# Two large cross attentions: one row of maxima, all adds of probabilities on GpSimd, another order of two shared bank groups

## The chip, the cores and the metric

The kernel runs on one core of one Trainium2 chip. The metric is the device time of one launch in microseconds (us), as the median of several runs. One launch computes the whole four-layer block for two batch items, one after the other.

## The reference

The block has four layers, each a cross attention and a feed-forward part, both added to x through a tanh gate. x is 1024 tokens by 256 features for each of two batch items; the context has 77 tokens. The change touches the attentions of layers 1 and 2, where keys and values come from the 1024 tokens of x and the 77 of the context together:

```python
# layer 1 (8 heads of 64), layer 2 (16 heads of 64); q, k, v are projections of x and of the context
sim = einsum('bhid,bhjd->bhij', q * dim_head ** -0.5, k)   # 1024 queries, 1101 keys
attn = softmax(sim)                                         # over the keys
out = einsum('bhij,bhjd->bhid', attn, v)                    # then the output projection, added to x
```

In layer 2 the roles of x and context are named the other way round and a layer norm follows; what the inner part computes is the same. Layers 0 and 3 attend to the 77 context tokens only and aren't touched.

## The kernel before, in words

`latent_attention` is called for layer 1 (`heads=8`, 4 pairs of heads) and for layer 2 (`heads=16`, 8 pairs). Everything is done in pairs of heads; a pair has two halves of 512 queries each, numbered g. The keys are cut in nine chunks of 128 (the last holds the 77 context tokens and a pad), so a half has nine chunks and a pair 18, numbered s. Each pair runs nine steps (`STEPS`), two chunks a step, in one loop `for n in range(pairs)` for each engine (TensorE from L1437, ScalarE L1658, VectorE L1780, GpSimd L1262). The order within a step is written out by hand on each engine, and semaphores join them. What counts here:

- **Scores and probabilities.** `scores` (L1363) makes a chunk of transposed scores for both heads in PA or PB: three products of rounded high and low parts (the float32r kind) and a fourth that subtracts the row maximum, with `max_rows` MR as its moving side and ones as weights. ScalarE's `exp` (L1640, L1642) writes the probabilities to one of six tiles PR. `values` (L1378) multiplies them with V in bank OB. A tile of PR is free again when its value product and its add are done.
- **The maxima.** They are computed a half ahead: `max_scores` (L1328; L1335 for the context keys) makes scores with queries on the partitions in the two banks PT and PV together (PTV), `max_part` (VectorE, L1715, L1717) reduces them to a part, nine parts a half. There is one such tile at a time, so the next matmul waits for the reduction. `MAX_AT` says at which places of which step the tiles stand; `max_group` and `max_parts` read it. `max_all` (L1724) takes the minimum of the (negated) parts, L1729 rounds it into column 0 of a spread tile NMS and L1731 writes the rest into column 1; `max_rows` (L1346) transposes NMS into bank PJ, and ScalarE's `rows_copy` (L1612) rounds it to MR. With ones as weights the fourth product sums both rows.
- **The sums.** The nine probability tiles of a half are added elementwise: GpSimd's `pool_add` (L1219) does the first six adds, VectorE's `dve_add` (L1738, L1741) the last two, the last over the 78 partitions that it has. `row_sums` (L1385) then sums over partitions into PJ, `invert` (L1749) takes the reciprocals in two pieces, GpSimd's `out_norm` (L1227) multiplies, ScalarE's `out_hi` (L1624) and GpSimd's `out_lo` (L1233) split the result, `project_out` (L207 to L209) projects it in PJ, in two pieces, and `add_out` (L1760) adds it to the destination.
- **The next pair.** Its keys and queries are projected in steps 0 to 2, through PTV (and PJ for the context keys), its weights split by GpSimd (`split_qk`, `split_wo`). Every second pair shares a V tile for two pairs, projected in five pieces through PJ by `project_v` and copied by `v_copy`.
- **Two shared bank groups.** PTV carries the maximum tiles and the projections of keys and queries. PJ carries context keys, rows of maxima, row sums, V pieces and output projections; each user waits for the reader of the one before.
- **Queues.** GpSimd's order in a pair is: (V weights), adds 1 to 4 of the first half, norm of the half before, add 5, its low part, add 6, splits of weights, adds 1 to 5 of the second half, norm of the first, add 6, its low part. SP only loads weights, behind the splits that free their tiles.

Before the loop, one tile of the second half's maxima is made, the rows of the first are transposed, and a second tile follows.

## Time and profile before

| | us |
|---|---|
| median of 3 runs | 3313.96 |
| lowest, highest | 3310.28, 3315.29 |
| the profiled execution | 3308.15 |
| its span, first to last instruction | 3306.2 |
| TensorE, VectorE, GpSimd, ScalarE busy in it | 2453.3, 1986.4, 1382.1, 1060.1 |
| the inner part of layer 1's attention, first batch item | 347 to some 600 |
| the inner part of layer 2's, first batch item | 862 to some 1350 |
| mean granted TensorE clock, share of full | 0.873 |

The profile is of one execution. PE is TensorE's matmul, PEld its weight load, DVE VectorE, ACT ScalarE, POOL GpSimd, SP SyncE. A row of a timeline has start, duration, engine, line, operation, output and inputs with their shapes, how often, and in brackets the idle time ahead and what ended it; "issue" stands where the profile names no releaser. Matmuls overlap, so an x8 row is eight of them in one piece. The second batch item runs the same program and looks alike, from 1978 and 2494 us on.

### The profile page before, as it was taken

The numbers are of one execution on the slowest core, as the hardware profiler recorded it, in microseconds if no ns is written. First come the engines' busy times: TensorE is split into PE (matmuls) and PEld (weight loads), VectorE is DVE, ScalarE is ACT, GpSimd is POOL, SyncE is SP. The second block draws the span as 40 slices with busy tenths as digits, with TensorE's granted clock in tenths as the row PEclk, the third lists the DMA queues.
The fourth block names the chain that finished last, engine by engine and source line by source line (L and its number), as shares of the span: only waits on it lengthen the run. The fifth ranks groups of instructions, "written<-read, shape, count | busy, mean of one in ns | idle before, by whom it ended". The sixth has DMA issues, their size and how long they took to land.

```text
span 3306.2 us, 39139 instructions
## 1 busy us (share of the span) xinstructions
PE 2453.3 (74%) x14552; PEld 1722.0 (52%) x14558; DVE 1986.4 (60%) x3091; ACT 1060.1 (32%) x1638; POOL 1382.1 (42%) x836
## 2 busy tenths in 40 slices
PE   2765898596799999547637559986968999984575
PEld 2653454486555555247537435545854555542464
DVE  4467566455566666565645665655555666666465
ACT  1222334122333343243512223331223334433234
POOL 2422556321465665415134125562224656562240
PEclk9677899698899999779857779997988999996788
DMA  3001000210000000000120010002100000000001
GB/s 97 16 1 29 7 2 2 77 39 6 20 7 7 11 2 3 10 10 14 36 78 2 0 29 7 4 1 77 39 15 12 9 10 6 3 2 10 10 21 40
DMA packets 100144, 63.77 MB, mean 19 GB/s; under 512 B 21086, under 2 KB 99192, under 8 KB 99704
## 3 DMA queue, kind: packets, MB, share of 16 engines
q1 hardware_dynamic: 99960, 61.34, 6.6%
q8 instruction: 112, 1.84, 0.2%
q14 instruction: 72, 0.59, 0.1%
HBM read 59.23 MB, written 2.10 MB: 19 GB/s over the span
## 4 chain that ended last, share of the span: by engine, by line
PE 55%; DVE 28%; issue 7%; ACT 5%; POOL 2%; POOLq 1%; DMA 1%; SPq 1%; DVEq 0%; ACTq 0%; PEldq 0%
PE PA L1378 8%; DVE neg_max_parts L1715 5%; PE PTV L1328 4%; PE PA L1363 4%; PE PTV L207 4%; PE PB L1363 4%; PE PTV L208 4%; PE PTV L209 4%; PE PA L207 3%; PE PB L207 3%; PE PA L208 3%; PE PA L209 3%; DVE inv_sums L1749 3%; PE PB L209 2%; PE PB L208 2%
## 5 line engine op out<-in xcount | busy, mean ns | idle before, releaser
L1219 POOL TENSOR_TENSOR p_sum<-p_sum,p 128x1024 f32<-128x1024 f32 x240 | 585.0, 2438 | 215.8 <-ACT p L1640 202.6
L1715 DVE TENSOR_REDUCE neg_max_parts<-PTV 128x2 f32<-128x1024 f32 x384 | 467.7, 1218 | 304.2 <-PE PTV L1328 304.2
L1378 PE MATMUL PA<-p,v 128*64 128x512 f32 (+1 forms) x1728 | 428.0, 611 | 6.3 <-ACT o_raw L1618 6.3
L1640 ACT ACTIVATE p<-PA 128x1024 f32<-128x1024 f32 x192 | 197.2, 1027 | 536.8 <-PE PA L1363 536.8
L1219 POOL TENSOR_TENSOR p_sum<-p,p 128x1024 f32<-128x1024 f32 x48 | 131.9, 2748 | 317.5 <-ACT p L1640 317.5
L1328 PE MATMUL PTV<-k_hi,q_hi 64*128 64x512 f32 x768 | 187.6, 484 | 84.6 <-DVE neg_max_parts L1715 80.6
L408 PE MATMUL PA<-ident,XN 128*128 128x128 f32 x168 | 39.3, 424 | 256.3 <-DVE XN L354 256.3
L1640 ACT ACTIVATE p<-PB 128x1024 f32<-128x1024 f32 x192 | 196.3, 1022 | 3.7 <-PE PB L1363 3.7
L1328 PEld LDWEIGHTS PTV<-k_hi,q_hi 64*128 64x128 f32 x768 | 75.3, 191 | 233.4 <-DVE neg_max_parts L1715 130.1
L1378 PEld LDWEIGHTS PA<-p,v 128*64 128x64 f32 (+1 forms) x1728 | 104.0, 137 | 168.8 <-issue 114.9
L1749 DVE RECIPROCAL inv_sums<-PB 128x256 f32<-128x256 f32 x96 | 166.7, 1743 | 34.0 <-PE PB L1385 34.0
L408 PEld LDWEIGHTS PA<-ident,XN 128*128 128x128 f32 x168 | 33.9, 226 | 259.4 <-issue 135.1
L1050 POOL TENSOR_SCALAR experts_hi<-experts_raw 128x3072 fp32r<-128x3072 f32 x10 | 27.7, 2774 | 238.5 <-PE PTV L209 139.9
L393 ACT ACTIVATE XN<-X,nmr,rstd 128x256 f32<-128x256 f32 x64 | 33.2, 589 | 282.6 <-DVE nmr L298 270.5
L2085 ACT ACTIVATE expert_tanh<-PA 128x512 f32<-128x512 f32 x64 | 38.3, 598 | 256.0 <-PE PA L209 147.0
L2103 DVE SCALAR_TENSOR_TENSOR expert_gate<-expert_tanh,PA 128x512 f32<-128x512 f32 x64 | 44.0, 688 | 124.4 <-ACT expert_tanh L2085 124.4
L207 PE MATMUL PB<-wo_hi,o_hi 128*128 128x256 f32 x192 | 69.0, 359 | 59.8 <-issue 38.4
L805 POOL TENSOR_TENSOR scores<-scores,row_max 128x1232 f32<-128x1232 f32 x32 | 72.1, 2253 | 91.1 <-DVE row_max L767 91.1
L1227 POOL TENSOR_TENSOR o_norm<-o_raw,inv_sums 128x512 f32<-128x512 f32 x48 | 61.4, 1278 | 111.5 <-DVE inv_sums L1749 111.5
L207 PE MATMUL PA<-scores_w_hi,XTh 128*128 128x390 f32 (+1 forms) x192 | 74.6, 389 | 42.0 <-DVE scores L760 19.8
L207 PE MATMUL PA<-experts_hi,XTh 128*128 128x512 f32 x192 | 78.7, 410 | 33.5 <-DVEq L194 29.3
L1760 DVE SCALAR_TENSOR_TENSOR attn_out<-PB,attn_out 128x512 f32<-128x512 f32 x64 | 43.8, 684 | 90.0 <-PE PB L209 90.0
(509 smaller groups left out, 7329.3 us busy)
## 6 DMA issues: line engine op xcount, KB each, us to landing
experts_raw<-in_L_ffn_w_dram SPq DMA_DIRECT2D x48, 256.0 KB, 4.2
experts_raw<-in_L_ffn_w_dram SPq DMA_DIRECT2D x12, 512.0 KB, 6.3
qk_raw<-in_L_xattn_Wq_dram SPq DMA_DIRECT2D x24, 128.0 KB, 2.3
X<-in_x_dram SPq DMA_DIRECT2D x2, 1024.0 KB, 7.5
prep_raw<-in_L_xattn_Wk_dram SPq DMA_DIRECT2D x16, 128.0 KB, 2.3
prep_raw<-in_L_xattn_Wv_dram SPq DMA_DIRECT2D x16, 128.0 KB, 2.4
prep_raw<-in_L_xattn_WqT_dram SPq DMA_DIRECT2D x16, 128.0 KB, 2.4
prep_raw<-in_L_xattn_Wo_dram SPq DMA_DIRECT2D x16, 128.0 KB, 2.5
```

Source lines behind the costliest of these rows:

```text
L207: pe.matmul(acc, lh, rh, start=first, stop=False)
L208: pe.matmul(acc, ll, rh, start=False, stop=False)
L209: return pe.matmul(acc, lh, rl, start=False, stop=last)
L408: ins = pe.transpose(BANKS[q][:, i * P:(i + 1) * P], XN[:, 4 * h + i, c * P:(c + 1) * P], ident[:])
L805: pool.tensor_tensor(s_, s_, mx[:, i % 2, :].unsqueeze(2).broadcast_to([P, HEADS, J]), ALU.subtract).then_inc(sub_done, 1)
L1219: pool.tensor_tensor(PS[g % 2][:], first, PR[s % R][:], ALU.add).then_inc(add_p, 1)
L1328: ins = pe.matmul(PTV[:, hd * HALF:(hd + 1) * HALF], QH[q][ROWS[hd], t * P:(t + 1) * P], KH[q][ROWS[hd], kh * HALF:(kh + 1) * HALF], start ...
L1363: ins = pe.matmul(SP_[s % 2][0:z - a, hd * HALF:(hd + 1) * HALF], ones_r[ROWS[hd], 0:z - a] if lhs is None else lhs[ROWS[hd], a:z], rhs[RO ...
L1378: ins = pe.matmul(OB[ROWS[hd], :], V[n // 2 % 2][0:kk, c, (n % 2) * P + hd * DH:(n % 2) * P + (hd + 1) * DH], PR[s % R][0:kk, hd, :], star ...
L1640: act.activation(PR[s % R][:], src, ACT.Exp).then_inc(ex, 1)
L1715: dve.tensor_reduce(NMX[g % 2][:, i % 2, :, i // 2], both, AX.X, ALU.max, negate=True).then_inc(m_red, 1)
L1749: dve.reciprocal(RI[:, part_], PJ[:, part_]).then_inc(inv, 1)
```

## The change

- `max_all` writes the minimum straight into column 0 of the spread tile. The rounding cast and the subtraction are gone, column 1 stays zero, and MR gets one rounded row instead of a rounded row and its rest. Its wait for the transposes of the tile before moves to the minimum.
- All eight adds of a half are GpSimd's. Adds 7 and 8 of the first half stand in front of the splits of weights, those of the second half at the start of the next pair, in front of V's weights. `exp` and `row_sums` wait for GpSimd's count alone.
- Three maximum tiles are made before the loop instead of two (`AHEAD`), step 1 has one less and step 8 one more, behind the value products.
- The row sums of the half before stand behind the second tile of step 2; those of the first half in step 6 in front of the value products. The reciprocals move with them.
- The pieces of V are made in another order and at other steps (`V_FIRST`, `V_TILES`): the context piece in step 0 of every second pair, one piece in step 5 and one in step 7 instead of 5, 6 and 8.
- In step 3 ScalarE's high part of the output stands behind the second exponential instead of between the two.

The diff, cut to its core (indentation shortened):

```diff
     ROWS = [slice(0, DH), slice(DH, P)]
-    POOL_ADDS, DVE_ADDS = 6, 2
+    POOL_ADDS = KC - 1
...
-    MAX_AT = [((2,), (3,), ()), ((), (4,), (5,)), ((6,), (7,), ()), ((), (8,), ()), ((9,), (10,), (11,)),
-              ((12,), (13,), ()), ((14,), (15,), ()), ((16,), (17,), ()), ((18,), (19,), ())]
+    MAX_AT = [((3,), (4,), ()), ((), (5,), ()), ((6,), (7,), ()), ((), (8,), ()), ((9,), (10,), (11,)),
+              ((12,), (13,), ()), ((14,), (15,), ()), ((16,), (17,), ()), ((18,), (19,), (20,))]
+    AHEAD = 3
+    V_FIRST = [0, 3]
+    V_TILES = [(0, 1), (2, 3), (TT,), (4, 5), (6, 7)]
...
         NMX = [sb(f"neg_max_parts{k}_{h}", [P, 3, 2, QT]) for h in range(2)]
-        NM = sb(f"neg_max{k}", [P, 2, QT])
...
     m_ps, m_red = signal(st + "_max_scores"), signal(st + "_max_part")
-    nm_min, nm_hi, nm_lo = signal(st + "_max"), signal(st + "_max_hi"), signal(st + "_max_lo")
+    nm_min = signal(st + "_max")
...
     pv_ps, o_sb = signal(st + "_pv"), signal(st + "_out_copied")
-    add_p, add_d = signal(st + "_sum_pool"), signal(st + "_sum_dve")
+    add_p = signal(st + "_sum")
...
             first = PS[g % 2][:]
-        pool.tensor_tensor(PS[g % 2][:], first, PR[s % R][:], ALU.add).then_inc(add_p, 1)
+        if i < KC - 1:
+            pool.tensor_tensor(PS[g % 2][:], first, PR[s % R][:], ALU.add).then_inc(add_p, 1)
+        else:
+            pool.tensor_tensor(PS[g % 2][0:JP], first[0:JP], PR[s % R][0:JP], ALU.add).then_inc(add_p, 1)
...
             g = 2 * n
+            if n:
+                pool_add(pool, g - 1, 7)
+                pool_add(pool, g - 1, 8)
...
             pool_add(pool, g, 6)
+            pool_add(pool, g, 7)
+            pool_add(pool, g, 8)
...
             out_lo(pool, g)
+        pool_add(pool, halves - 1, 7)
+        pool_add(pool, halves - 1, 8)
...
     def project_v(pe, m, i, bank):
-        for t in ((2 * i, 2 * i + 1) if i < 4 else (TT,)):
+        for t in V_TILES[i]:
...
     def max_rows(pe, g):
-        pe.wait_ge(nm_lo, g + 1)
+        pe.wait_ge(nm_min, g + 1)
...
     def row_sums(pe, g):
-        pe.wait_ge(add_d, DVE_ADDS * (g + 1))
+        pe.wait_ge(add_p, POOL_ADDS * (g + 1))
...
         max_rows(pe, 0)
-        max_scores(pe, 1, 1)
+        for i in range(1, AHEAD):
+            max_scores(pe, 1, i)
...
             build = n + 1 < pairs
-            vg, vi = n // 2 + 1, 2 * (n % 2)
+            vg, vi = n // 2 + 1, n % 2
...
                 project_k(pe, n + 1, 1, PV)
+            if vbuild and vi:
+                pe.wait_ge(x_add, 2 * (g - 2) + 2)
+                project_v(pe, vg, 2, PJ)
...
             if build:
-                if n:
+                if vbuild and vi:
+                    pe.wait_ge(v_sb, 5 * vg + 3)
+                elif n:
...
             values(pe, s + 1)
-            max_group(pe, n, 1, 2)
...
+            max_group(pe, n, 2, 0)
+            scores(pe, s + 4)
+            scores(pe, s + 5)
+            max_group(pe, n, 2, 1)
...
                 row_sums(pe, g - 1)
...
-            max_group(pe, n, 2, 0)
-            scores(pe, s + 4)
-            scores(pe, s + 5)
-            max_group(pe, n, 2, 1)
...
                 pe.wait_ge(vw_lo, n_v * (vg + 1))
-                project_v(pe, vg, vi, PJ)
+                project_v(pe, vg, V_FIRST[vi], PJ)
...
             if vbuild:
-                pe.wait_ge(v_sb, 5 * vg + vi + 1)
-                project_v(pe, vg, vi + 1, PJ)
-            values(pe, s + 10)
-            values(pe, s + 11)
-            if vbuild:
-                pe.wait_ge(v_sb, 5 * vg + vi + 2)
+                pe.wait_ge(v_sb, 5 * vg + V_FIRST[vi] + 1)
...
             row_sums(pe, g)
+            values(pe, s + 10)
+            values(pe, s + 11)
...
             values(pe, s + 13)
+            pe.wait_ge(inv, 2 * (g + 1))
+            if vbuild:
+                project_v(pe, vg, V_FIRST[vi] + 1, PJ)
...
             max_group(pe, n, 8, 1)
-            pe.wait_ge(inv, 2 * (g + 1))
+            if vbuild:
+                pe.wait_ge(v_sb, 5 * vg + V_FIRST[vi] + 2)
...
             values(pe, s + 15)
+            max_group(pe, n, 8, 2)
...
                 pe.wait_ge(mr, g + 3)
-            if vbuild and vi:
-                project_v(pe, vg, 4, PJ)
-                pe.wait_ge(v_sb, 5 * (vg + 1))
...
     def v_copy(act, m, i, bank):
         act.wait_ge(v_ps, 5 * m + i + 1)
-        if i < 4:
-            act.activation(V[m % 2][:, 2 * i:2 * i + 2, :].rearrange("p c e -> p (c e)"), bank, ACT.Copy
+        if V_TILES[i][0] < TT:
+            t = V_TILES[i][0]
+            act.activation(V[m % 2][:, t:t + 2, :].rearrange("p c e -> p (c e)"), bank, ACT.Copy
...
             g_, c_ = (s - R) // 9, (s - R) % 9
-            if c_ <= POOL_ADDS:
-                act.wait_ge(add_p, POOL_ADDS * g_ + max(1, c_))
-            else:
-                act.wait_ge(add_d, DVE_ADDS * g_ + c_ - POOL_ADDS)
+            act.wait_ge(add_p, POOL_ADDS * g_ + max(1, c_))
...
             build = n + 1 < pairs
-            vg, vi = n // 2 + 1, 2 * (n % 2)
+            vg, vi = n // 2 + 1, n % 2
...
                 exp(act, s + 2 * j)
-                if j == 3 and n:
-                    out_hi(act, g - 1)
...
                         k_hi(act, n + 1, 1, PV)
+                    if vbuild and vi:
+                        v_copy(act, vg, 2, PJ)
...
                 if j == 3:
+                    if n:
+                        out_hi(act, g - 1)
...
                     if vbuild:
-                        v_copy(act, vg, vi, PJ)
-                if j == 6 and vbuild:
-                    v_copy(act, vg, vi + 1, PJ)
+                        v_copy(act, vg, V_FIRST[vi], PJ)
+                if j == 7 and vbuild:
+                    v_copy(act, vg, V_FIRST[vi] + 1, PJ)
...
                     rows_copy(act, g + 2)
-                if j == 8 and vbuild and vi:
-                    v_copy(act, vg, 4, PJ)
...
     def max_all(dve, g):
...
         if g:
-            dve.wait_ge(nm_lo, g)
-        dve.tensor_reduce(NM[:], NMX[g % 2][:, :, :, :].rearrange("p k h t -> p h t k"), AX.X, ALU.min
+            dve.wait_ge(nm_ps, g)
+        dve.tensor_reduce(NMSv[:, :, :, 0], NMX[g % 2][:, :, :, :].rearrange("p k h t -> p h t k"), AX.X, ALU.min
                           ).then_inc(nm_min, 1)
-        dve.wait_ge(nm_min, g + 1)
-        if g:
-            dve.wait_ge(nm_ps, g)
-        dve.tensor_copy(NMSv[:, :, :, 0].bitcast(F32R), NM[:]).then_inc(nm_hi, 1)
-        dve.wait_ge(nm_hi, g + 1)
-        dve.tensor_tensor(NMSv[:, :, :, 1], NM[:], NMSv[:, :, :, 0], ALU.subtract).then_inc(nm_lo, 1)
...
-    def dve_add(dve, g, i):
-        s = 9 * g + POOL_ADDS + 1 + i
-        dve.wait_ge(ex, s + 1)
-        if i == 0:
-            dve.wait_ge(add_p, POOL_ADDS * (g + 1))
-            dve.tensor_tensor(PS[g % 2][:], PS[g % 2][:], PR[s % R][:], ALU.add).then_inc(add_d, 1)
-        else:
-            dve.wait_ge(add_d, DVE_ADDS * g + 1)
-            dve.tensor_tensor(PS[g % 2][0:JP], PS[g % 2][0:JP], PR[s % R][0:JP], ALU.add).then_inc(add_d, 1)
...
         max_all(dve, 0)
-        max_part(dve, 1, 0)
-        max_part(dve, 1, 1)
+        for i in range(AHEAD):
+            max_part(dve, 1, i)
...
             max_parts(dve, n, 0, 0)
-            if n:
-                dve_add(dve, g - 1, 1)
...
                 k_lo(dve, n + 1, 2, PJ)
-            max_parts(dve, n, 1, 2)
             max_parts(dve, n, 2, 0)
+            max_parts(dve, n, 2, 1)
...
                 invert(dve, g - 1, 0)
-            max_parts(dve, n, 2, 1)
-            if n:
...
             max_parts(dve, n, 5, 0)
-            dve_add(dve, g, 0)
             max_parts(dve, n, 5, 1)
-            dve_add(dve, g, 1)
...
             max_parts(dve, n, 6, 1)
...
+            invert(dve, g, 0)
             max_parts(dve, n, 7, 0)
-            invert(dve, g, 0)
+            invert(dve, g, 1)
...
                 max_all(dve, g + 2)
-            invert(dve, g, 1)
...
             max_parts(dve, n, 8, 1)
+            max_parts(dve, n, 8, 2)
             add_out(dve, g, 0)
-            dve_add(dve, g + 1, 0)
         add_out(dve, halves - 2, 1)
-        dve_add(dve, halves - 1, 1)
```

## Rows read from the trace of the kernel before

**Rows 1.** The page: busy time by engine; the chain that ended last, by engine.
```profile
PE 2453.3 (74%) x14552; PEld 1722.0 (52%) x14558; DVE 1986.4 (60%) x3091; ACT 1060.1 (32%) x1638; POOL 1382.1 (42%) x836
...
PE 55%; DVE 28%; issue 7%; ACT 5%; POOL 2%; POOLq 1%; DMA 1%; SPq 1%; DVEq 0%; ACTq 0%; PEldq 0%
```

**Rows 2.** Busy time by stretch (stretch, length, engines, granted clock): layer 2, one pair.
```profile
862.00:1330.00 468.00, 428.68 (x2718) 250.59 (x2716) 301.05 (x296) 183.04 (x226) 280.59 (x159) 0.99 0.02 6
...
2651.00:2714.70 63.70, 58.75 (x376) 34.42 (x374) 41.69 (x43) 25.00 (x31) 38.30 (x23) 1.00 0.03 7
```

**Rows 3.** TensorE's waits (total us, times, longest): 347 to 578, then 862 to 1330.
```profile
PE PTV L1328 <- DVE neg_max_parts L1715: 11.9, 14, 1.5
PE PB L1346 <- DVE neg_max_spread L1731: 7.8, 4, 2.5
PE PB L207 <- issue: 1.8, 2, 0.9
...
PE PTV L1328 <- DVE neg_max_parts L1715: 19.2, 31, 1.4
PE PB L1346 <- DVE neg_max_spread L1731: 11.2, 7, 1.8
PE PB L207 <- issue: 3.6, 4, 0.9
PE PB L207 <- ACT v L1608: 1.4, 3, 0.5
```

**Rows 4.** Timeline of a steady pair of layer 2, where TensorE waits.
```profile
2651.25 2.22 DVE L1731 TENSOR_TENSOR neg_max_spread<-neg_max,neg_max_spread 128x8 f32<-128x8 f32 x1
...
2653.61 0.63 PE L1346 MATMUL PB<-ident,neg_max_spread 128*128 128x128 f32 x4 [1.79 <-DVE neg_max_spread L1731]
...
2661.29 0.49 PE L1328 MATMUL PTV<-k_hi,q_hi 64*128 64x512 f32 x2 [0.42 <-DVE neg_max_parts L1715]
...
2682.27 0.50 PE L1328 MATMUL PTV<-k_hi,q_hi 64*128 64x512 f32 x2 [0.62 <-DVE neg_max_parts L1715]
...
2686.14 0.36 PE L207 MATMUL PB<-wo_hi,o_hi 128*128 128x256 f32 x1 [0.91 <-issue]
...
2688.74 0.40 PE L1363 MATMUL PB<-q_hi,k_lo 64*128 64x512 f32 x2
...
2688.97 0.40 PE L1363 MATMUL PB<-max_rows,ones_rounded 64*128 64x512 f32 x2
...
2690.13 0.50 PE L1328 MATMUL PTV<-k_hi,q_hi 64*128 64x512 f32 x2 [0.77 <-DVE neg_max_parts L1715]
...
2703.10 0.50 PE L1328 MATMUL PTV<-k_hi,q_hi 64*128 64x512 f32 x2 [0.32 <-DVE neg_max_parts L1715]
```

**Rows 5.** Groups of VectorE over the span (count, busy us, mean ns, idle before).
```profile
L1715 DVE TENSOR_REDUCE neg_max_parts<-PTV 128x2 f32<-128x1024 f32 x384 | 467.7, 1218 | 304.2 <-PE PTV L1328 304.2
L1749 DVE RECIPROCAL inv_sums<-PB 128x256 f32<-128x256 f32 x96 | 166.7, 1743 | 34.0 <-PE PB L1385 34.0
...
L1738 DVE TENSOR_TENSOR p_sum<-p_sum,p 128x1024 f32<-128x1024 f32 x48 | 58.3, 1215 | 0.0
...
L1731 DVE TENSOR_TENSOR neg_max_spread<-neg_max,neg_max_spread 128x8 f32<-128x8 f32 x48 | 45.9, 957 | 1.6
...
L1724 DVE TENSOR_REDUCE neg_max<-neg_max_parts 128x8 f32<-128x24 f32 x48 | 8.7, 181 | 2.0
```

**Rows 6.** Timeline of the same pair: GpSimd's first add of each half.
```profile
2663.85 2.56 POOL L1219 TENSOR_TENSOR p_sum<-p,p 128x1024 f32<-128x1024 f32 x1 [6.84 <-ACT p L1640]
...
2690.51 2.93 POOL L1219 TENSOR_TENSOR p_sum<-p,p 128x1024 f32<-128x1024 f32 x1 [4.47 <-ACT p L1640]
```

**Rows 7.** Timeline of layer 1's last pair: four adds, and TensorE behind GpSimd.
```profile
571.22 9.96 POOL L1219 TENSOR_TENSOR p_sum<-p_sum,p 128x1024 f32<-128x1024 f32 x4
...
585.99 0.58 PE L207 MATMUL PB<-wo_hi,o_hi 128*128 128x256 f32 x1 [2.81 <-POOL o_lo L1233]
```

**Rows 8.** Timeline of layer 1's start: the last tile before the loop, the first in it.
```profile
345.35 0.80 PE L1328 MATMUL PTV<-k_hi,q_hi 64*128 64x512 f32 x2 [0.28 <-DVE neg_max_parts L1715]
...
347.56 0.80 PE L1328 MATMUL PTV<-k_hi,q_hi 64*128 64x512 f32 x2 [1.41 <-DVE neg_max_parts L1715]
```

## The prediction

> **What bounds the kernel now.** I read the page's busy shares and its chain first. TensorE is busy for three quarters of the span and holds 55% of the chain, VectorE 28%, GpSimd 2% [rows 1]. Then the busy time by stretch, for one attention's inner part and for one steady pair of heads. In the pair TensorE is busy 58.75 of 63.70 us at a granted clock of 1.00 (its 2.4 GHz level), while VectorE and GpSimd have 22 and 25 us free [rows 2]. So the pair lasts as long as TensorE's work plus TensorE's waits, and nobody else fills it. Third, what TensorE waits for: in layer 2's stretch mostly two things of VectorE's, 19.2 us for the reductions that free the two banks of the maximum pass (PTV) and 11.2 us for the tile of maxima; layer 1's stretch shows the same pair of causes with 11.9 and 7.8 us [rows 3]. Fourth, the timeline of one pair, to see at which place of the order each wait stands [rows 4]: 1.79 us before the transposes of the maxima, 0.42 behind the output projection, 0.62 and 0.77 at the pair's end where the two reciprocals or the add stand between two reductions, 0.91 before the output projection (shown as "issue"; GpSimd's low part of the output has just ended), 0.32 behind the row sums. The change touches all of these but the 0.42.
>
> **One row of maxima.** Before, the minimum is followed by a cast and a subtraction, then the transposes. The reduction over the parts takes 0.18 us, the subtraction 0.96 on average for 8 elements a partition [rows 5], and 2.22 in the steady pair, where the transposes wait for it [rows 4]. It reads two tensors in SBUF while GpSimd adds, and I read its length as standing until GpSimd's instruction ends. The change keeps only the reduction and lets it write into the tile. In the pair shown the subtraction starts at 2651.25, behind minimum and cast; TensorE's work ahead of the transposes ends at 2653.61 - 1.79 = 2651.82. The minimum alone is ready over 0.6 us before that, so the whole wait goes: 7.8 us in layer 1, 11.2 in layer 2 [rows 3]. ScalarE's copy of the rows, the next thing, lies beside the next scores' first three products.
>
> **The adds.** Per pair four adds leave VectorE (two of 1.22 us [rows 5], two over 78 partitions) and come to GpSimd, where an add costs 2.49 (9.96 for four in a row [rows 7]). They are queued ahead of the splits of weights and of the next half's first add. GpSimd waits 6.84 us before the first add of one half and 4.47 before that of the other [rows 6]; two adds are 5.0. The first gap covers them; the second falls 0.5 short, but the next exponentials leave it room again at once. The row sums wait for the eighth add; they are asked for two steps or more later. Price on the path: nothing. If this cover were gone, what stands behind the adds on GpSimd (the output's norm and low part, then the output projection on TensorE) would come later by up to 5.0 us a half.
>
> The Trainium skill speaks against this part: its GPSIMD Engine Reference, section "Engine selection", says to put elementwise adds on VectorE because GpSimd is about twice as slow with two inputs. This trace agrees with the ratio (2.49 against 1.22, [rows 5, 7]). By that rule, as an estimate with the rows' durations, 4 x 1.27 = 5.1 us more of engine time come to each of 24 pairs, 122 us, and the kernel would get slower; the rival on GpSimd below is how that would have to happen here.
>
> **The order.** The reciprocals (1.74 us each [rows 5]) now stand one step apart or behind both reductions, the row sums come before two value products instead of behind, the second projection of values moves behind the reciprocals, and the tile added in step 8 fills the place before the output projection. I go through the steps with the durations above. Row sums of the first half at the end of scores 6; reduction, reciprocal, reduction, reciprocal, last part and minimum then follow on VectorE, at most 3 x 1.22 + 2 x 1.74 + 0.18 = 7.3 us [rows 5], while TensorE has a step and a half of work up to the next tile, 1.5 x 58.75 / 9 = 9.8 us [rows 2]. At the pair's end no reciprocal and no add stands between two reductions: no 0.62 and no 0.77. The row sums come before a projection and two value products, about half a step or 3 us earlier, and so do norm and low part of the output: no 0.91. Row sums behind the second tile of step 2: no 0.32. Left of the waits for reductions stay, per batch item, 0.42 per middle pair (2 in layer 1, 6 in layer 2), and two waits of 1.4 in the start and the first pair, where two tiles follow each other with no work between (the kind shown in [rows 8]): 11.9 - 0.8 - 2.8 = 8.3 us go in layer 1, 19.2 - 2.5 - 2.8 = 13.9 in layer 2. With them go 1.8 and 3.6 + 1.4 before projections [rows 3]. Removed in all: 7.8 + 8.3 + 1.8 = 17.9 and 11.2 + 13.9 + 5.0 = 30.1.
>
> What the order adds. (a) A new wait: the tile added in step 8 stands just before the output projection, and the next pair's first tile follows it; that is the place of the 0.42 today, so 0.42 for each pair but the last, 1.3 and 2.9. (b) The start now computes a third tile ahead before the first scores: 347.56 - 345.35 = 2.2 us [rows 8] in each. (c) The last pair has no projections and GpSimd runs there without a pause (four adds in 9.96) until the output projection, which already waits 2.81 for it [rows 7]. What TensorE saves earlier in this pair it loses here. I take 1.0 for it, because GpSimd's adds no longer overlap VectorE's; in layer 1 the stretch holds that pair's wait for the tile of maxima, the longest one of 2.5 [rows 3], so -1.5 there and +1.0 in layer 2, where it lies outside. (d) A wait costs more than its row: tiles that follow start 0.23 apart, the one behind the 0.77 wait starts 1.16 after its predecessor [rows 4], 0.16 more. Behind longer products it is less, so I take 0.12 for a net 11 and 28 waits, 1.3 and 3.3.
>
> **The sum.** Layer 1: 17.9 - 1.3 - 2.2 - 1.5 + 1.3 = 14.2. Layer 2: 30.1 - 2.9 - 2.2 + 1.0 + 3.3 = 29.3. Two batch items: 87 us. Bounds: at most the new wait is nothing, the last pair gives its 2.5 on top and the start's third tile hides, 2 x (1.3 + 2.9 + 4.4 + 2.5) = 22 more; at least the last pair gives nothing, the surcharge is nothing and each pair keeps one 0.77: 2 x (2 + 4.6 + 10 x 0.77) = 29 less, with the three and seven pairs before the last. The profiled execution took 3308.15 us, its span of 3306.2 and 2 us around it, and lies 5.8 below the median of the runs shown, 3313.96. So 3221 for such a one and 3227 as a median, 3205 to 3256 by the bounds. About 0.2% (7 us) is what a measurement can tell from no change.
>
> **Rivals.** *VectorE stays the limit at the pair's end.* The second projection of values and the transposes now wait for both reciprocals. If VectorE comes one reciprocal late, TensorE stands 1.74 in each of 24 pairs, 42 us back: 3269. For it: from row sums to minimum its queue is seven instructions without a gap. Against it: 9.8 - 7.3 = 2.5 us of slack above. 0.15.
>
> *The minimum, written straight into the tile, waits for GpSimd as the subtraction did.* Then the 5.3 + 11.2 per batch item stay: 3260. Against it: the same reduction takes 0.18 as a mean over 48 [rows 5], which leaves no room for a stall, though GpSimd is busy for 60% of a pair [rows 2]; only its output's place and stride are new. Beside this, the GPSIMD Engine Reference of the Trainium skill, "Key points", names as contending those VectorE instructions with two SBUF inputs or in a two-port mode; by that rule the rival is out if a reduction runs in neither. 0.06.
>
> *GpSimd becomes the limit (slower than before).* Place: after the last adds of a half, in front of the next half's first add, where the second gap is already 0.5 short of two adds. If GpSimd does not catch up, the output's low part, then the output projection and the exponentials that need a free probability tile come late; two of the four adds then lie on the path: 24 x 5.0 = 120 us against 87 saved, 3347. It decides when the first add starts more than about 5 us late. Against it: GpSimd's 38.3 us of a pair become 48.3, of some 59. 0.05.
>
> *The change doesn't do what it says*: the waits only move to the next reduction, since all tiles still pass one pair of banks: 3314. The number of tiles is unchanged, but VectorE has 4 x 1.22 + 2 x 0.96 = 6.8 us less to do in a pair [rows 5]. 0.02.
>
> *More than the sum* (waits inside merged products that no row shows): 3200. 0.04.
>
> **How the numbers follow.** The forecast has what is left, 0.68. The range 3205 to 3272 takes in the bounds and the first two rivals, and leaves out the last three, 0.11, and some tail. Faster 0.93, same 0.02, slower 0.05.
>
> **What would show it.** No wait of the transposes (L1346) longer than 0.2 us outside the first or last pair; the minimum still at 0.18; a steady pair of 59 to 60 us instead of 63.7; TensorE's waits for reductions at 0.4 twice a pair; GpSimd busy near 48 us of it and its first add of the second half with a small wait before it; in the last pair a wait of 4 to 5 us for the output's low part. Wrong would be a minimum above 0.5 us, waits of TensorE on reciprocals, or row sums that wait for GpSimd.

## The result, and the profile after

Timed beside the kernel before, the changed kernel takes 3208.72 us (median of 4 runs, 3207.16 to 3212.04) against 3313.4 (4 runs, 3310.28 to 3315.29): a ratio of 0.9686, 95% interval 0.967 to 0.9703, 104.7 us less. The forecast was 3227 with a range from 3205 to 3272. The profiled execution took 3207.41 us with a span of 3205.7.

The page after, its busy times and its chain by engine (answering to [rows 1]):

```profile
PE 2440.0 (76%) x14558; PEld 1726.8 (54%) x14558; DVE 1797.5 (56%) x2899; ACT 1058.3 (33%) x1638; POOL 1575.9 (49%) x932
...
PE 65%; DVE 19%; ACT 5%; issue 5%; POOL 3%; POOLq 1%; DMA 1%; SPq 1%; DVEq 0%; ACTq 0%; PEldq 0%
```

TensorE has the same work; its share of the chain rose from 55% to 65%, and VectorE's fell by nine points. Busy time by stretch, layer 2 and then two neighbouring pairs of it (answering to [rows 2]):

```profile
845.00:1277.00 432.00, 420.23 (x2714) 250.73 (x2716) 241.66 (x238) 182.22 (x226) 334.44 (x186) 0.99 0.02 7
1050.35:1109.10 58.75, 57.91 (x378) 34.60 (x376) 33.33 (x33) 24.88 (x31) 48.12 (x29) 1.00 0.03 8
1109.10:1168.50 59.40, 58.52 (x384) 35.24 (x382) 33.33 (x33) 25.28 (x32) 46.27 (x27) 1.00 0.03 7
```

A pair lasts 58.75 to 59.4 us instead of 63.7, of which TensorE is free 0.84 to 0.88; GpSimd rose to 46 to 48. TensorE's waits in layer 1 (347 to 558) and layer 2 (845 to 1277), answering to [rows 3]:

```profile
PE PTV L1340 <- DVE neg_max_parts L1729: 6.5, 9, 1.4
PE PA L1390 <- ACT o_raw L1635: 1.6, 2, 0.8
PE PTV L207 <- DVE neg_max_parts L1729: 1.4, 1, 1.4
...
PE PTV L1340 <- DVE neg_max_parts L1729: 9.6, 16, 1.4
PE PTV L207 <- DVE neg_max_parts L1729: 1.4, 1, 1.4
PE PA L1390 <- ACT o_raw L1635: 0.8, 1, 0.8
```

There is no row for the transposes (now L1358) and none of "issue" ahead of a projection. The two waits left in a pair, from its timeline, and GpSimd's first add of the second half, right behind the weights' splits (answering to [rows 4] and [rows 6]):

```profile
1058.97 0.50 PE L1340 MATMUL PTV<-k_hi,q_hi 64*128 64x512 f32 x2 [0.42 <-DVE neg_max_parts L1729]
...
1061.83 0.72 POOL L1188 TENSOR_TENSOR qk_lo<-qk_raw,qk_hi 128x256 fp32r<-128x256 f32 x1
1062.51 2.38 POOL L1222 TENSOR_TENSOR p_sum<-p,p 128x1024 f32<-128x1024 f32 x1
...
1083.77 0.51 PE L1340 MATMUL PTV<-k_hi,q_hi 64*128 64x512 f32 x2 [0.42 <-DVE neg_max_parts L1729]
```

The groups over the span (answering to [rows 5]): the minimum into the tile, and GpSimd's later adds:

```profile
L1738 DVE TENSOR_REDUCE neg_max_spread<-neg_max_parts 128x8 f32<-128x24 f32 x48 | 8.7, 182 | 2.0
...
L1222 POOL TENSOR_TENSOR p_sum<-p_sum,p 128x1024 f32<-128x1024 f32 x288 | 685.0, 2378 | 145.2 <-ACT p L1654 128.5
L1224 POOL TENSOR_TENSOR p_sum<-p_sum,p 78x1024 f32<-78x1024 f32 x48 | 114.2, 2379 | 9.1 <-ACT p L1656 2.2 <-POOL p_sum L1222 0.9
```

In layer 1's last pair TensorE stands behind the low part, 4.41 us instead of 2.81 (answering to [rows 7]):

```profile
568.75 0.39 PE L207 MATMUL PB<-wo_hi,o_hi 128*128 128x256 f32 x1 [4.41 <-POOL o_lo L1238]
```

To compare the whole, I cut each timeline at an attention's first maximum reduction, its first exponential and the end of its last `add_out`. Gaps are TensorE's idle times over 0.12 us between the first exponential and the end (taken from the timeline, so unnamed ones count; their number in brackets); the rest is covered (the last `add_out`, behind TensorE's last work, too). The first batch item (the second agrees within 0.2 us):

| us | layer 1 before | after | layer 2 before | after |
|---|---|---|---|---|
| whole attention | 279.8 | 261.6 | 535.8 | 500.0 |
| start, to the first exponential | 24.3 | 26.4 | 25.1 | 27.0 |
| gaps behind it | 35.1 (28) | 19.4 (13) | 49.9 (51) | 22.2 (21) |
| covered behind it | 220.4 | 215.8 | 460.8 | 450.8 |

Over both items that is 108 us less; the rest of the kernel, which the change doesn't touch, took some 8 us more in the profiled execution. Most of it lies between the two items (587.0 us instead of 583.8, at a mean granted clock of 0.73 instead of 0.75) and behind the last attention (297.8 instead of 294.4, 0.76 instead of 0.78). No run tests why.

### The profile page after: what moved, and what is told of

Its sections match the earlier page's. It is cut to its first block, busy times and chain, and to the rows that moved or that the text cites. A ratio compares the mean times of both kernels' runs of the same rounds, so it can differ in the third digit from the quotient of the medians.

```text
span 3205.7 us, 38989 instructions
## 1 busy us (share of the span) xinstructions
PE 2440.0 (76%) x14558; PEld 1726.8 (54%) x14558; DVE 1797.5 (56%) x2899; ACT 1058.3 (33%) x1638; POOL 1575.9 (49%) x932
## 4 chain that ended last, share of the span: by engine, by line
PE 65%; DVE 19%; ACT 5%; issue 5%; POOL 3%; POOLq 1%; DMA 1%; SPq 1%; DVEq 0%; ACTq 0%; PEldq 0%
PE PA L1390 11%; PE PA L1375 6%; PE PB L1375 6%; PE PTV L1340 5%; PE PTV L207 4%; PE PTV L208 4%; PE PTV L209 4%; PE PA L207 4%; PE PA L208 3%; PE PA L209 3%; DVE neg_max_parts L1729 3%; PE PB L207 3%; PE PB L209 2%; PE PB L208 2%; POOL p_sum L1222 2%
## 5 line engine op out<-in xcount | busy, mean ns | idle before, releaser
L1222 POOL TENSOR_TENSOR p_sum<-p_sum,p 128x1024 f32<-128x1024 f32 x288 | 685.0, 2378 | 145.2 <-ACT p L1654 128.5
L1222 POOL TENSOR_TENSOR p_sum<-p,p 128x1024 f32<-128x1024 f32 x48 | 113.8, 2372 | 92.6 <-ACT p L1654 92.4
L1050 POOL TENSOR_SCALAR experts_hi<-experts_raw 128x3072 fp32r<-128x3072 f32 x10 | 27.7, 2774 | 235.8 <-PE PTV L209 138.2
L1224 POOL TENSOR_TENSOR p_sum<-p_sum,p 78x1024 f32<-78x1024 f32 x48 | 114.2, 2379 | 9.1 <-ACT p L1656 2.2
L207 PE MATMUL PA<-experts_hi,XTh 128*128 128x512 f32 x192 | 78.2, 407 | 33.5 <-DVEq L194 29.3
```

The lines of the kernel that those rows point to most:

```text
L207: pe.matmul(acc, lh, rh, start=first, stop=False)
L1222: pool.tensor_tensor(PS[g % 2][:], first, PR[s % R][:], ALU.add).then_inc(add_p, 1)
L1224: pool.tensor_tensor(PS[g % 2][0:JP], first[0:JP], PR[s % R][0:JP], ALU.add).then_inc(add_p, 1)
```

## The experiments

Each is timed against the kernel before; what it saves or costs is the difference of medians, and two kernels of the study are told apart by their ratios' intervals.

**One row alone** (the kernel before, with the cast and the subtraction dropped; the waits between them are left out here):

```diff
-dve.tensor_reduce(NM[:], ..., ALU.min)
-dve.tensor_copy(NMSv[:, :, :, 0].bitcast(F32R), NM[:])
-dve.tensor_tensor(NMSv[:, :, :, 1], NM[:], NMSv[:, :, :, 0], ALU.subtract)
+dve.tensor_reduce(NMSv[:, :, :, 0], ..., ALU.min)
```

> Before, with the one row of maxima alone (cast and subtraction gone). My theory, the wait for the spread tile is on the path and nothing takes its place: its waits are 2 x (7.8 + 11.2) = 38 us, of which some 9 lie in last pairs and are lost to GpSimd again, plus 2 to 5 for the restart and for VectorE's shorter queue in step 7: 31 to 35 us faster than before, about 3280. Rival one, parts only pay together, because the order holds TensorE elsewhere: under 15 us. Rival two, the reduction into the tile waits for GpSimd: it takes over 0.5 us on average instead of 0.18, and nothing is gained.

Measured: 3245.21, ratio 0.9798 (0.9781 to 0.9814), 68.7 us saved, twice the expected. TensorE's waits in layer 2, 862 to 1320:

```profile
PE PTV L1327 <- DVE neg_max_parts L1714: 12.7, 22, 1.3
PE PB L207 <- issue: 3.7, 4, 0.9
```

The wait for the tile went, and besides 6.5 us of the waits for reductions. The trace of before shows why, at the pair's end, where I had put a wait of 0.62 down to the reciprocal. Four operations follow on VectorE, and TensorE waits at the end for the reduction:

```profile
2678.43 0.18 DVE L1724 TENSOR_REDUCE neg_max<-neg_max_parts 128x8 f32<-128x24 f32 x1
2678.64 0.62 DVE L1729 CAST neg_max_spread<-neg_max 128x8 fp32r<-128x8 f32 x1
...
2679.30 0.17 DVE L1731 TENSOR_TENSOR neg_max_spread<-neg_max,neg_max_spread 128x8 f32<-128x8 f32 x1
2679.39 1.75 DVE L1749 RECIPROCAL inv_sums<-PB 128x256 f32<-128x256 f32 x1
2681.05 1.16 DVE L1715 TENSOR_REDUCE neg_max_parts<-PTV 128x2 f32<-128x1024 f32 x1
```

The cast (0.62) and the subtraction (0.17) put the reciprocal off by 0.8 us, more than the wait. Without them the reciprocal alone still fits. So the row removes 1.79 + 0.62 = 2.4 us of a steady pair, by estimate 58 us in 24; the gaps of the timelines fell by 57.3 in all (10.8 and 10.7 in layer 1, 18.0 and 17.8 in layer 2). Another 9.5 us are covered time in the profiled execution.

**All adds on GpSimd alone.** `pool_add` 7 and 8 in place of `dve_add`, at the places of the change; the order and the two rows as before.

> Before, with all eight adds on GpSimd alone, order and two rows as they were. My theory: GpSimd's time lies beside TensorE's, and only the 0.77 us wait behind VectorE's add at the pair's end goes, with its restart about 0.95 in each of 20 pairs: 15 to 20 us faster, about 3295. Rival, the two times slower add is on the path: slower than before, up to 120 us. Rival two, the subtraction, which waits for GpSimd's instruction, meets a fuller GpSimd and gives part back: 0 to 10 us faster.

Measured: 3287.14, ratio 0.9932 (0.9907 to 0.9958), 26.8 us saved, more than the 15 to 20 expected; the prediction had priced this part at nothing. In layer 2, 862 to 1320, the waits for reductions fell from 19.2 us to 13.3, and the wait for the tile of maxima stayed (11.1 us, before 11.2), so the subtraction gave nothing back:

```profile
PE PTV L1338 <- DVE neg_max_parts L1722: 13.3, 23, 1.4
PE PB L1356 <- DVE neg_max_spread L1738: 11.1, 7, 1.8
```

**The order alone.** The maximum tiles' places, the start, the row sums, reciprocals and pieces of V as in the change; two rows and VectorE's adds kept.

> The changed kernel with two rows and with VectorE's two adds a half at their old places: the new order alone. My theory: the waits of 0.62, 0.91, 0.32 and 0.47 us go with 0.2 each for the restart, about 2.6 us in each of 20 pairs, minus 0.6 for the new wait and minus 2.2 at each of four starts: 30 to 40 us faster, about 3278. Rival, the order only pays when VectorE's adds are gone: under 15 us.

Measured: 3285.61, ratio 0.9916 (0.9899 to 0.9932), 28.4 us saved, just under the 30 to 40 expected. The waits in layer 2, 862 to 1320, show what it gave and what it cost beside [rows 3]:

```profile
PE PB L1349 <- DVE neg_max_spread L1739: 18.8, 8, 2.7
PE PTV L1331 <- DVE neg_max_parts L1723: 10.8, 22, 1.3
```

The waits for reductions fell from 19.2 to 10.8 and the "issue" ones are gone, but the wait for the tile of maxima grew from 11.2 to 18.8.

**The changed kernel with two rows** (the cast and the subtraction put back).

> The changed kernel with the two rows of maxima back. My theory: 31 to 35 us slower than the changed kernel, about 3242. If the subtraction meets GpSimd more often now, with its eight adds, up to 45 slower. Rival, parts overlap: under 20 slower.

Measured: 3272.44, ratio 0.9877 (0.9861 to 0.9894): 63.7 us of the 104.7 are lost, more than the 45 expected at most. One of its waits, with what VectorE and GpSimd do:

```profile
1066.53 1.27 POOL L1239 TENSOR_TENSOR o_lo<-o_norm,o_hi 128x512 fp32r<-128x512 f32 x1 [1.16 <-ACT o_hi L1642]
1066.56 0.18 DVE L1739 TENSOR_REDUCE neg_max<-neg_max_parts 128x8 f32<-128x24 f32 x1
1066.78 1.05 DVE L1744 CAST neg_max_spread<-neg_max 128x8 fp32r<-128x8 f32 x1
1067.75 4.86 POOL L1223 TENSOR_TENSOR p_sum<-p_sum,p 128x1024 f32<-128x1024 f32 x2
1067.86 2.26 DVE L1746 TENSOR_TENSOR neg_max_spread<-neg_max,neg_max_spread 128x8 f32<-128x8 f32 x1
...
1070.27 0.41 PE L1359 MATMUL PB<-ident,neg_max_spread 128*128 128x128 f32 x2 [2.72 <-DVE neg_max_spread L1746]
```

Compare the ends. The cast begins inside GpSimd's `out_lo` and ends with it (1067.83 against 1067.80). The subtraction begins as the next add does, and lasts about as long as one of the two adds of that row, until 1070.12. So the cast that was held brings the subtraction to the start of the next GpSimd instruction, and the subtraction lasts as long as a whole one. The minimum, started inside the same `out_lo`, takes its 0.18. The busy time of the stretches around that wait (the next to last three figures are granted clock, DMA share, GB/s) shows a second price:

```profile
1066.00:1070.00 4.00, 1.55 (x8) 0.29 (x4) 3.90 (x4) 0.45 (x1) 3.47 (x2) 1.00 0.00 0
1071.00:1076.00 5.00, 5.00 (x28) 3.40 (x30) 2.50 (x3) 2.66 (x3) 3.83 (x2) 0.66 0.01 3
1076.00:1080.00 4.00, 3.58 (x20) 1.73 (x18) 2.39 (x4) 0.00 (x0) 3.44 (x7) 1.00 0.10 33
```

Behind the wait TensorE is busy without a break and yet has a mean granted clock of 0.66, part of it at the 1.2 GHz level; 5 us at 0.66 are 1.7 us lost. From 862 to 1320 there are four such stretches here and one in the kernel before, whose wait is 1.8. In all, layer 2 is 26.0 us longer here than in the changed kernel: 16.7 of gaps and 9.4 of covered time.

**The cast alone held.** The changed kernel, with the minimum into a small tile and a cast into the transposed one, without the subtraction.

> The changed kernel, with the minimum written into a small tile first and then cast (one source, 8 elements) into the tile that is transposed; no subtraction, one row. Theory 'what cost time in the two-row scheme was that an 8-element cast and subtraction of VectorE wait for the end of GpSimd's running instruction, and the minimum does not': the cast takes 0.2 to 2.4 us instead of about 0.06, mean 1.0 to 1.2 with GpSimd busy 80% of the pair; of the 64 us that two rows cost on this kernel between a third and a half comes back: 3230 to 3245 us, and recorded TensorE waits for the spread tile of 0.3 to 1.5 us per pair. Rival 'only the subtraction (two sources in SBUF) waits': cast stays near 0.1 us and the time at 3209 to 3215.

Measured: 3204.43, ratio 0.9676 (0.9663 to 0.9689), no difference from the changed kernel. Its group over the span:

```profile
L1744 DVE CAST neg_max_spread<-neg_max 128x8 fp32r<-128x8 f32 x48 | 40.2, 837 | 1.7
```

TensorE's waits for it in layer 2, 845 to 1290:

```profile
PE PB L1359 <- DVE neg_max_spread L1744: 3.4, 7, 0.9
```

The mechanism was as expected, the cast takes 0.84 us as a mean and up to 2.0 where one that is not held takes 0.17; its price was not, since the transposes come nearly that much later anyway. So what costs the changed kernel with two rows its time is the subtraction behind the cast. In the kernel before, at the same place, the cast is not held, and the subtraction right behind it ([rows 4], 2.22 us) lasts until the end of the add that began just before it all the same:

```profile
2651.04 0.17 DVE L1729 CAST neg_max_spread<-neg_max 128x8 fp32r<-128x8 f32 x1
2651.09 2.35 POOL L1219 TENSOR_TENSOR p_sum<-p_sum,p 128x1024 f32<-128x1024 f32 x1
```

A held cast is thus one way for the subtraction to meet the start of an add, and not the only one. No run has the subtraction without the cast.

**Between the value products.** The changed kernel with two of its tiles moved in TensorE's order (so in step 4, likewise in step 8):

```diff
 values(pe, s + 6)
-values(pe, s + 7)
 max_group(pe, n, 4, 2)
+values(pe, s + 7)
```

> The changed kernel with the score tile of step 4 and that of step 8 moved between the two value products that stood ahead of them (TensorE's order alone; VectorE, ScalarE and GpSimd keep theirs). In the changed kernel's trace TensorE waits 0.42 us twice per pair at the following tile's reduction (for instance at 1058.97 and 1083.77), with the tile issued directly behind the previous work and only one project_out as cover. Theory 'the remaining gaps are tile waits that the order sets': both waits go, 12 pairs per layer, so 24 x 2 x 0.42 = 20 us less recorded gap, and up to 5 us more if the clock gate gives something back: 3184 to 3190 us. Rival 'the wait moves to the add_out that follows': 3205 to 3209, with a wait in project_out's second half of about 0.4 us in its place.

Measured: 3192.8, ratio 0.9635 (0.9622 to 0.9648), 16 us less than the changed kernel, some 3 short of the range expected (its 12 pairs are those of both layers). One pair of layer 2:

```profile
1046.50:1104.90 58.40, 58.40 (x380) 34.65 (x378) 33.63 (x34) 24.88 (x31) 48.41 (x29) 1.00 0.03 8
```

TensorE is busy all of it: both waits of 0.42 went, and the `add_out` rival is out. The kernel gained a little less than the waits' 20 us: from one pair's minimum to the next pair's it takes 58.7 and 58.1 us by turns, where the changed kernel takes 59.4 and 58.7, so 0.6 to 0.7 less and not 0.84.

**VectorE's two adds back**, on the changed kernel. The expectation names the wrong adds: it is the last two of each half, 7 and 8, that went back.

> The changed kernel with adds 2, 4, 6 and 8 of each half given back to VectorE, the row and the order kept. Theory 'the adds on VectorE stand ahead of the reductions that TensorE waits for': adding them alone saved 27 us on the kernel before; here the reductions have more slack from the order, so 12 to 27 us slower than the changed kernel: 3221 to 3236. Rival (the skill's rule that GpSimd is slower than VectorE for such adds, GPSIMD Engine Reference, Engine selection): 3209 or faster.

Measured: 3215.53, ratio 0.9711 (0.9698 to 0.9724), 7 us more than the changed kernel (each against the kernel before that was timed beside it). The intervals just overlap, so the times alone do not tell the two apart. The traces point the same way: the waits for reductions in layer 2, 845 to 1277, are 13.2 us instead of 9.6, and the attentions of the first batch item 0.9 and 5.5 us longer:

```profile
PE PTV L1330 <- DVE neg_max_parts L1722: 13.2, 23, 1.4
```

The adds' part is small once the row and the order are in.

**Row and adds together**, with the order of before.

> The kernel before with the one row and all adds on GpSimd, the order as before. Alone the row saved 68.7, the adds 26.8; row and order together 97.4, all three 104.7. If row and adds remove different waits: 95 us saved, 3218. If they share (the minimum's neighbours and the adds stand between the same reductions at the pair's end): 75 to 85 us saved, 3229 to 3239.

Measured: 3228.7, ratio 0.9745 (0.9731 to 0.9758), 84.4 us saved. With it all combinations are there:

| saved, us | | with the row |
|---|---|---|
| neither adds nor order | 0 | 68.7 |
| adds | 26.8 | 84.4 |
| order | 28.4 | 97.4 |
| adds and order | 41.5 | 104.7 |

The row gives 58 to 69 whatever stands beside it. The order gives 15 to 29. The adds give 27 alone and 7 as the last part: they take away operations that stand before the reductions, and by the waits above the other two parts give the reductions slack by other means. The order is itself a bundle (tiles, start, sums, pieces of V, ScalarE's high part) that no run takes apart.

**How much room GpSimd had.** One, then two more adds of 1024 elements per half behind its eighth, into a tile that nobody reads (in 44 of the 48 halves; the last of each attention has none).

> The changed kernel with one further add of 1024 elements a partition on GpSimd per half, behind its eighth add, into a tile that nobody reads; the result is the same. It asks how much room GpSimd had left. In the changed kernel's steady pair GpSimd is busy 46 to 48 of 59 us; before the second half's output norm its idle time is 0.15 + 0.27 + 0.34 us, and the low part ends at 1081.33 while the output product reads it at 1082.61: 1.3 us to spare. Theory 'GpSimd is near but not at the limit': of an add of 2.4 us one half's is absorbed (3.9 us idle there), the other's makes the low part 0.4 us late, 10 pairs x 2 layers' sets x 0.4 = 8, with a clock or restart cost up to 15: 3212 to 3224 us. Rival 'GpSimd is the limit already': 48 x 2.4 = 115 us, 3320. Rival 'plenty of room': 3208.

> As e9_extra1 with two such adds per half (4.9 us). GpSimd would be busy 57 of 59 us in a steady pair. By the same account the low part is 4.9 - 0.8 - 1.3 = 2.8 us late in the one half and up to 1 us in the other: 20 pairs x 2.8 to 3.8 = 56 to 76 us, 3265 to 3290 us, with TensorE waiting for o_lo. Rival 'plenty of room': under 3220.

Measured: 3211.11 (0.9694, 0.9679 to 0.9709), no difference, and 3256.38 (0.9821, 0.9803 to 0.9839), 48 us more. The added instruction took 1.89 us, not 2.4, since both its inputs are the same small tile. In the second, one pair's last adds, low part and output projection:

```profile
1093.83 2.38 POOL L1225 TENSOR_TENSOR p_sum<-p_sum,p 128x1024 f32<-128x1024 f32 x1
1096.16 1.27 POOL L1250 TENSOR_TENSOR o_lo<-o_norm,o_hi 128x512 fp32r<-128x512 f32 x1
...
1097.53 0.36 PE L207 MATMUL PB<-wo_hi,o_hi 128*128 128x256 f32 x1 [1.51 <-issue]
```

The row says "issue", but the projection starts 0.1 us behind the low part's end (1097.43), for which the program makes it wait: it waits for GpSimd. So there was room for one such instruction a half, 3.8 us a pair, and not for two. Both times are a little under what was expected.

**The end alone.** In the last pair adds 7 and 8 of the first half and 5 to 8 of the second are VectorE's, and GpSimd's norm and low part come two adds earlier; the count is split so that each engine has its own.

```diff
-for i in range(1, 6): pool_add(pool, g + 1, i)
+for i in range(1, before_norm + 1): pool_add(pool, g + 1, i)      # 5, in the last pair 3
 out_norm(pool, g)
-pool_add(pool, g + 1, 6)
+pool_add(pool, g + 1, before_lo)                                  # 6, in the last pair 4
 out_lo(pool, g)
```

> The changed kernel with the attention's end alone changed: in the last pair adds 7 and 8 of the first half and 5 to 8 of the second on VectorE, GpSimd's output norm and low part two adds earlier. The pass over the end in e8_best was 5.0 us (layer 2) and 6.8 us (layer 1) shorter than in the changed kernel, from the last minimum to the end; if the end does it alone, 2 x 5.0 + 2 x 6.8 = 24 us: 3183 to 3188 us. If part of that was the tiles between value products: 3188 to 3195.

Measured: 3179.88, ratio 0.9597 (0.9583 to 0.961), 29 us less than the changed kernel. From the last minimum to the end layer 1 now takes 42.6 us instead of 49.4, layer 2 42.4 instead of 47.3, and the wait of 4.41 has no row. Over both batch items the ends give 23 of the 29 us; in the profiled executions the other 5 lie outside the attentions, where nothing was changed.

**All of it.** End, start (two tiles ahead, the third in step 1 between two value products) and tiles between value products.

> The changed kernel with three things more: the two tiles between value products as in e5_between; the start of each attention with two tiles of the next half's maximum ahead of the first exponential instead of three; and at the end of each attention the last adds of the last two halves on VectorE, with GpSimd's output work earlier. Expected beside the changed kernel: 20 to 25 less from the tiles, 2 x (1.0 to 2.1) less from the start, 2 x 4 less from the wait of the last output product for its low part (4.4 and 3.9 us in the changed kernel's trace) and 0 to 8 from the final sum: 3172 to 3182 us. If starts and ends are bound by something else: no better than e5_between.

Measured: 3164.77, ratio 0.9556 (0.9543 to 0.9569), the fastest version, 44 us under the changed kernel and 7 under the range expected. The start is 24.3 and 24.8 us again instead of 26.4 and 27.0. In the attentions of the profiled executions the parts add up: 10.8 us from the tiles, 21.4 from the end and 8.6 from the starts, 41.4 with all three. TensorE's waits in layer 2 from 845 to 1270 are all that is left:

```profile
PE PTV L207 <- DVE neg_max_parts L1743: 1.4, 1, 1.4
PE PTV L1351 <- DVE neg_max_parts L1743: 0.9, 3, 0.3
PE PA L1401 <- ACT o_raw L1647: 0.8, 1, 0.8
```

## Why the prediction was right, and where it was not

The kernel got faster by the mechanism forecast, within the range, by 104.7 us instead of 87. By the prediction's own terms, for one batch item, from the table of the result:

| us | layer 1 forecast | measured | layer 2 forecast | measured |
|---|---|---|---|---|
| waits removed, less the new wait and the last pair's part | 15.1 | 15.7 | 28.2 | 27.7 |
| start | -2.2 | -2.1 | -2.2 | -1.9 |
| surcharge of a wait, clock | 1.3 | 4.6 | 3.3 | 10.0 |
| sum | 14.2 | 18.2 | 29.3 | 35.8 |

The measured time lies 18 us under the forecast and 4 above the range's lower end. Of the rivals, "more than the sum" (3200) is the one that came true in part: the extra time is covered time that no row of a wait shows.

- **The waits.** Right as a sum, within 0.6 us. The steady pair, the two 0.42 that stay, the transposes without a wait, GpSimd at 48 us and the wait of 4 to 5 us in the last pair (4.41) came as "What would show it" said. GpSimd's first add has no wait before it at all, where I had expected a small one.
- **The term that was mis-sized** is (d), "A wait costs more than its row": 1.3 and 3.3 us forecast, 4.6 and 10.0 measured. Part of the difference is the granted clock, for which the term had nothing. Behind the first exponential TensorE is at the 1.2 GHz level (a granted clock of 0.50) for 20.0 us before and 16.8 after in layer 1, and for 19.2 and 12.3 in layer 2. At half the clock that is worth at most half as much, 1.6 and 3.5 us gained. It leaves at least 3.0 and 6.5 us over 15 and 30 fewer gaps, so 0.2 us a wait or a little more, where I took 0.12. These are the stretches of layer 2 with the lower clock, in the kernel before:

```profile
851.50:868.60 17.10, 10.79 (x48) 7.09 (x48) 8.36 (x11) 2.45 (x3) 0.00 (x0) 0.50 0.09 27
1083.00:1088.00 5.00, 5.00 (x29) 3.30 (x30) 2.13 (x2) 2.73 (x3) 2.61 (x5) 0.66 0.24 74
1356.00:1377.00 21.00, 10.35 (x36) 6.47 (x36) 8.40 (x8) 1.23 (x2) 3.81 (x4) 0.68 0.00 0
```

And in the changed kernel:

```profile
836.00:853.00 17.00, 10.70 (x48) 7.09 (x48) 8.04 (x8) 1.92 (x3) 0.00 (x0) 0.50 0.04 13
1306.00:1311.00 5.00, 4.22 (x19) 2.39 (x19) 1.38 (x2) 0.00 (x0) 4.21 (x2) 0.66 0.00 0
1317.00:1324.10 7.10, 3.27 (x12) 2.71 (x12) 1.38 (x2) 0.63 (x1) 1.47 (x2) 0.52 0.00 0
```

- Layer 2's start has the same 17 us at the lower clock in both kernels, and only its last 2.5 and 2.0 us lie behind the first exponential. What the change removes in layer 2 is the stretch at 1083, behind one of the waits of 1.8 us, and 3 of some 13 us at the attention's end. Why the rest of it moved is not shown. The term (b), 2.2 us for a third tile, was read from rows at the lower clock (0.80 us in [rows 8] against 0.50 in the steady pair) and held.
- Outside the attentions the kernel took some 8 us more in the profiled execution, for which the prediction had no term.
- **How the sum falls on the parts** was wrong, though its total held. I gave the row 38 us (the tile's waits), the adds nothing and the order the rest. The row alone gives 68.7. The step that failed is the reading behind "At the pair's end no reciprocal and no add stands between two reductions: no 0.62 and no 0.77": the 0.62 needed the cast and the subtraction too, which stood in the same queue ahead of the reciprocal, and went with them alone. And "Price on the path: nothing" counted only what GpSimd's adds cost, not what their going gives VectorE's reductions: 7 to 27 us, by what else is changed. VectorE also has more taken off than the 6.8 us a pair that the prediction names (41.69 us busy before, 33.33 after): it left out the cast and took the adds over 78 partitions at 1.22 us, where they take 1.65.
- **Rivals.** VectorE a reciprocal late: no such wait exists. The minimum waiting for GpSimd: 0.182 us as a mean of 48, out. GpSimd the limit: not reached; the limit lies 3.8 to 7.6 us a pair further on. The rule of the Trainium skill's GPSIMD Engine Reference, section "Engine selection", has the ratio right (2.38 against 1.22 us), but here taking the adds from VectorE saved 26.8 us alone; GpSimd had idle time and VectorE's place in the queue was on the path.
- The Trainium skill's page "SBUF — State Buffer", section "Who interferes with whom", says that a VectorE copy or cast in a two-port mode and a GpSimd instruction exclude each other for the whole instruction, that an operation with two inputs in SBUF contends with a GpSimd instruction that reads SBUF, and that a `tensor_reduce` on trn2 never contends. These traces agree: cast 1.05, subtraction 2.26, minimum 0.18 us at the same place. Which mode the cast ran in they do not show.

## What to carry to other kernels

- An eight-element operation can cost what the other engine's thousand-element one costs. Where VectorE works beside a busy GpSimd, count casts and two-input operations at up to the length of GpSimd's instruction (here up to 2.27 us for 8 elements), and two in a row as up to one whole instruction more.
- Put a wait down to everything that stands in the releaser's queue since it was last idle, not to its last or longest member: removing the cheapest of them may be enough.
- The same part is worth 7 or 27 us depending on what else is changed. What each part gives has to be asked with and without the others. And the ends of the four attentions held at least 23 us, more than the 16 us that the waits left in the steady pairs gave.

## What the runs showed that I had not expected

- Two-input adds of VectorE lengthen GpSimd's. GpSimd's first add of a half takes 2.37 us after; with VectorE's adds beside it (changed kernel, the two adds back) it takes 2.64, as this group says. The kernel before has 2.75, and with all adds on GpSimd alone 2.37:

```profile
L1221 POOL TENSOR_TENSOR p_sum<-p,p 128x1024 f32<-128x1024 f32 x48 | 126.8, 2641 | 283.4 <-ACT p L1647 283.4
```

- In layer 2 of the changed kernel with two rows, four of six waits of 2.7 us were followed by a stretch at the lower clock, and each of the four cost at least 1.7 us more than its row. In the kernel before it was one of six waits of 1.8 us in layer 2, and none of three of 2.2 to 2.5 us in layer 1.
- An output projection that waits for GpSimd's low part shows as "issue" or as `o_lo`; only the ends of both tell it.
